# Row maxima of the second query tile: one VectorE instruction over two PSUM banks, and the pieces moved ahead of a pair's weighted sums

**Trace summary.** One profiled execution on the slowest core, in us unless ns is written; L12 is line 12 of the kernel. 1 busy time (PEld: TensorE's weight loads), 2 busy tenths in 40 slices (PEclk: granted clock), 3 DMA queues, 4 the chain that ended last, 5 costly groups with the idle time before them and its releaser, 6 DMA issues.

```text
span 279.1 us, 6017 instructions; the slowest of 8 cores (276.1 to 279.1 us)
## 1 busy us (share of the span) xinstructions
PE 259.3 (93%) x2292; PEld 199.7 (72%) x2292; DVE 178.2 (64%) x514; ACT 131.7 (47%) x295; POOL 43.2 (15%) x110
## 2 busy tenths in 40 slices
PE   7999999999989999999799989899999999879893
PEld 7988887879876788866488868675556454447782
DVE  0445579534767566887458996448977889952223
ACT  2377145962325762216751045564557554347520
POOL 5001200016000052000044531031111101120100
PEclk9999999999999999999999999999999999999998
DMA  5999111398860227700019820439200000000001
GB/s 119 349 215 190 71 33 46 93 195 193 133 113 1 75 71 145 127 0 2 0 29 205 153 40 2 115 115 186 43 4 2 2 2 2 0 4 4 2 0 38
DMA packets 15820, 21.76 MB, mean 78 GB/s; under 512 B 3056, under 2 KB 14064, under 8 KB 15408
## 3 DMA queue, kind: packets, MB, share of 16 engines
q1 hardware_dynamic: 15792, 21.38, 35.0%
HBM read 15.48 MB, written 3.80 MB: 69 GB/s over the span
## 4 chain that ended last, share of the span: by engine, by line
PE 66%; DVE 13%; SPq 6%; issue 5%; DMA 5%; ACT 4%; POOL 0%; DVEq 0%; ACTq 0%; POOLq 0%
PE ps L1176 23%; PE ps L1250 18%; PE ps L1364 7%; PE ps L1318 6%; DMA mask<-in_need_row 5%; PE ps L1348 5%; DVE ps L982 3%; PE ps L1308 2%; PE ps L1168 1%; SPq L616 1%; PE ps L1344 1%; DVE stat L1043 1%; DVE y L1041 1%; DVE yh L1049 1%; ACT relu L823 1%
## 5 line engine op out<-in xcount | busy, mean ns | idle before, releaser
L1250 PE MATMUL ps<-wd,hT 128*128 128x256 f32 x256 | 58.1, 380 | 0.0
L1176 PE MATMUL ps<-xT,wall 128*128 128x512 f32 x192 | 51.8, 415 | 0.7 <-DVE mxp L982 0.6
L1250 PEld LDWEIGHTS ps<-wd,hT 128*128 128x128 f32 x256 | 48.0, 190 | 6.2
L982 DVE CUSTOM_DVE_ANT_0 ps<-ps,mask 128x512 f32<-128x512 f32 x64 | 43.5, 702 | 2.8 <-PE ps L1318 2.6
L1176 PEld LDWEIGHTS ps<-xT,wall 128*128 128x128 f32 x192 | 35.9, 189 | 8.6 <-DVE mxp L982 0.9
L895 ACT ACTIVATE pr<-ps 128x512 f32<-128x512 f32 (+3 forms) x64 | 28.2, 498 | 19.9 <-PE ps L1348 19.6
L1318 PE MATMUL ps<-K,Q 128*128 128x512 bf16 (+1 forms) x64 | 24.7, 388 | 2.6 <-DVE mxp L982 0.9
L1348 PE MATMUL ps<-Q,K 128*128 128x128 bf16 (+6 forms) x384 | 26.2, 206 | 0.0
L1086 DVE TENSOR_REDUCE mxp<-ps 128x1 f32<-128x512 f32 x32 | 21.6, 689 | 6.8 <-PE ps L1318 6.3
L1176 PE MATMUL ps<-wall,xT 128*128 128x264 f32 (+1 forms) x132 | 24.7, 324 | 0.8 <-ACT moe L833 0.5
L1348 PEld LDWEIGHTS ps<-Q,K 128*128 128x128 bf16 x384 | 22.0, 98 | 4.4
(11 more groups left out here) (124 smaller groups left out, 379.1 us busy)
## 6 DMA issues: line engine op xcount, KB each, us to landing
k_parts_d<-parts SPq DMA_DIRECT2D x8, 384.0 KB, 3.1
K<-k_parts_d SPq DMA_DIRECT2D x4, 768.0 KB, 9.0
raw_x<-in_xT SPq DMA_DIRECT2D x8, 256.0 KB, 6.4
K<-ones SPq DMA_DIRECT2D x4, 512.0 KB, 5.9
K<-k_parts_d SPq DMA_DIRECT2D x4, 512.0 KB, 11.6
raw_u<-in_up_w SPq DMA_DIRECT2D x4, 256.0 KB, 6.4
wd<-in_down_w SPq DMA_DIRECT2D x1, 1024.0 KB, 8.6
x<-in_x SPq DMA_DIRECT2D x2, 512.0 KB, 8.0
```

The source lines that it names most:

```text
L982: return nc.vector.tensor_tensor_reduce(scores, scores, mask[:, first:first + w], 1.0, LOWEST, ALU.add, ALU.max, dst)
L1176: mm = nc.tensor.matmul(dst, lhs(a, k), rhs(b, k), start=(n == 0), stop=(n == 3 * len(chunks) - 1))
L1250: mm = nc.tensor.matmul(ps[:, bank_of(ring), 0:D], hid[:, i, P * j:P * j + P], wd[:, i, :], start=(i == 0), stop=(i == IC - 1))
```

**Starting point.**

| | us |
|---|---|
| measured, median of 3 (range) | 282.19 (281.92 to 283.31) |
| profiled execution, span of the slowest of 8 cores | 279.1 |
| PE busy | 259.3 (93%) |
| DVE busy | 178.2 (64%) |
| ACT busy | 131.7 (47%) |
| PE and DVE busy, 195 to 205 us | 9.63 and 8.86 of 10 |
| PE and DVE busy, 225 to 235 us | 9.68 and 9.04 of 10 |
| PE and DVE busy, 235 to 245 us | 8.96 and 9.27 of 10 |

**Computes.**

```python
def _L0_attn_ref(x, Wq, Wk, Wv, Wo):          # HEADS = 16, HEAD_DIM = 16
    Q = split_heads(x @ Wq.T); K = split_heads(x @ Wk.T); V = split_heads(x @ Wv.T)
    scores = jnp.einsum('bhqd,bhkd->bhqk', Q, K) / jnp.sqrt(jnp.float32(HEAD_DIM))
    scores = jnp.where(causal, scores, jnp.float32(-jnp.inf))
    attn = jax.nn.softmax(scores, axis=-1)
    out = jnp.einsum('bhqk,bhkd->bhqd', attn, V)
    return out.transpose(0, 2, 1, 3).reshape(b, s, HIDDEN) @ Wo.T

x = x + 0.5 * _L0_ffn_ref(_layernorm(x, axis=-1), ...)
x = x + _L0_attn_ref(_layernorm(x, axis=-1), Wq, Wk, Wv, Wo)
x = x + 0.5 * _L0_ffn_ref(_layernorm(x, axis=-1), ...)
```

**Patch.** A piece of the late maxima (phases 1 and 2) is now one head over 1024 scores: two matmuls into banks 2 and 3 and one VectorE instruction over both. It writes the head's maximum straight into `mcol`, so the small reductions over two halves are gone for these phases. The next piece's matmuls wait until that one instruction is done with both banks. The turn of a group's maxima (`mturn`) goes to bank 0 in place of a slot of the ring, two (whole) pieces after its group. The stretch is issued by pairs of steps: two scores, then the piece (or a projection), then the two sums.

```diff
-TURN_LATE = 5
+TURN_LATE = 2
...
-    early, late = maxima(0), maxima(1) + maxima(LATE)
+    early, late = maxima(0), maxima(1, LATE)
...
+    def pair(*what):
         nonlocal done
+        for e in range(done, min(done + RUN, len(steps))):
+            add(("s", e))
+        for e in what:
+            if isinstance(e, int):
+                feed(late, e, "max1")
+            elif e[0] == "early":
+                feed(early, len(early), "max0")
+            else:
+                add(e)
+        if done >= LAG:
+            for e in range(done - LAG, done - LAG + RUN):
+                sums(e)
+            between(done - LAG + RUN - 1)
+        done += RUN
...
-    for j in range(TC):
-        values(end, (j,))
-        score(1)
-        feed(late, 1, "max1")
-    while late:
-        score(1)
-        feed(late, 1, "max1")
-    score(len(steps) - done + LAG)
+    for j in range(0, TC, 2):
+        pair(("v", end, j), 1, ("v", end, j + 1))
+    while done < len(steps) + LAG:
+        pair(1)
...
-        elif e[0] == "mturn" and e[1] == 0:
+        elif e[0] == "mturn":
             banks[e] = (0,)
+        elif e[0] == "max1":
+            banks[e] = (2, 3)
...
-                    dst = mxp[:, f, h, k:k + 1]
-                    last = masked_max(scores, CH * k, CH, dst) if f == LATE else nc.vector.tensor_reduce(dst, scores, AX.X, ALU.max)
+                    first, last = BANKS[event]
+                    scores = ps[:, first:last + 1, :].rearrange("p b s -> p (b s)")
+                    dst = mcol[:, f, h:h + 1]
+                    last = masked_max(scores, 0, HALF, dst) if f == LATE else nc.vector.tensor_reduce(dst, scores, AX.X, ALU.max)
...
-                    nc.tensor.matmul(ps[:, bank_of(event), :], Q[0:r, 1, h, :], K[2 * (f - 1) + k][0:r, h, :], start=True,
-                                     stop=True).then_inc(max1_full, 1)
+                    for k, bank in enumerate(BANKS[event]):
...
+                        mm = nc.tensor.matmul(ps[:, bank, :], Q[0:r, 1, h, :], K[2 * (f - 1) + k][0:r, h, :], start=True, stop=True)
+                    mm.then_inc(max1_full, 1)
```

More of the change, by code:

```diff
@@ L96, in make_order, with maxima, turned @@
     add = order.append
-    def maxima(f):
+    def maxima(*phases):
         steps, pieces, turns = [], 0, []
[L101 to L117, removed]
+        def turned(f, g):
+            steps.append(("mturn", f, g))
             if f == LATE:
                 steps.append(("scale_first", g))
+        for f in phases:
+            early = f == 0
+            for s, g, j in itertools.product(range(2 if early else 1), range(NG), range(G)):
+                steps.append(("max", G * g + j, s) if early else ("max", f, G * g + j))
+                pieces += 1
+                while turns and turns[0][0] <= pieces:
+                    turned(*turns.pop(0)[1:])
+                if (s or not early) and j == G - 1:
+                    steps.append(("top", f, g))
+                    if f == LATE:
+                        steps.append(("factor", g))
+                    turns.append((pieces + (TURN_AFTER if early else TURN_LATE), f, g))
+        for at, f, g in turns:
+            steps += [("pause", f)] * (at - pieces)
+            turned(f, g)
             pieces = at
         return steps
-    early, late = maxima(0), maxima(1) + maxima(LATE)
+    early, late = maxima(0), maxima(1, LATE)
     def feed(rows, n, kind):
@@ L217, in make_order @@
     done = 0
-    def score(n):
-        nonlocal done
[L222 to L241, removed]
@@ L243, in make_order @@
-    end = NC - 1
[L244 to L260, removed]
-    feed(late, 1, "max1")
-    add(("turn", "b", end, 1))
@@ L263, in make_order, with sums @@
-    score(2)
-    feed(late, 1, "max1")
[L265 to L270, removed]
-    for j in range(TC):
-        values(end, (j,))
-        score(1)
-        feed(late, 1, "max1")
-    while late:
-        score(1)
-        feed(late, 1, "max1")
-    score(len(steps) - done + LAG)
+    def sums(i):
+        add(("pv", i))
+        f, g, kt = steps[i]
+        at = kt - first_key(f)
+        if at == TILES - 1:
+            add(("acc", f, g))
@@ new lines, in between @@
+    def between(i):
+        f, g, kt = steps[i]
+        at = kt - first_key(f)
+        if at == 1 and NG * f + g:
+            add(("accT", f - (g == 0), (g - 1) % NG))
+        elif (f, g, at) == (1, 0, 3):
+            add(("attT", 0))
+        elif (f, g, at) == (1, 0, 5):
+            add(("proj", 0))
+        elif (f, g, at) == (1, 1, 3):
+            add(("turn", "a", NC, 0))
+            statistics("a", NC)
+    def pair(*what):
+        nonlocal done
+        for e in range(done, min(done + RUN, len(steps))):
[12 more added lines that the diff above has]
+        done += RUN
@@ new lines, in make_order @@
+    end = NC - 1
+    pair(("v", end - 1, 0), ("norm", NT - 1), ("stats", "b", end, TC - 1), ("mean", "b", end))
+    pair(("v", end - 1, 1), ("root", "b", end), 1)
+    pair(("v", end - 1, 2), ("early",))
+    pair(("v", end - 1, 3), ("rows", "b", end), ("turn", "b", end, 0))
+    pair(("turn", "b", end, 1))
+    pair(1)
+    pair(("k", end, 0))
+    pair(("k", end, 1), ("k2", end, 0), ("k2", end, 1), ("stack", end))
+    for j in range(0, TC, 2):
+        pair(("v", end, j), 1, ("v", end, j + 1))
@@ L279, in make_order @@
+    while done < len(steps) + LAG:
+        pair(1)
+    assert not late
     first, second = NC, NC + 1
@@ L320, in psum_banks @@
 def psum_banks():
-    rings = {"up": (2, 3), "k": (2, 3), "max0": (2, 3), "max1": (2, 3), "mturn": (2, 3), "down": (4, 5), "v": (4, 5), "moe": (6, 7), "max0m": (6, 7)}
+    rings = {"up": (2, 3), "k": (2, 3), "max0": (2, 3), "down": (4, 5), "v": (4, 5), "moe": (6, 7), "max0m": (6, 7)}
     used = {2: 0, 4: 0, 6: 0, 8: 0}
@@ L399, in build @@
         route = tiny("route", [P, 2])
-        mxp = tiny("mxp", [P, PHASES, H, 2])
+        mxp = tiny("mxp", [P, H, 2])
         mcol = tiny("mcol", [P, PHASES, H])
@@ L581, in released, with last_of_group @@
             return v_done, TC * what[0] + what[1] + 1
+        def last_of_group(f, g):
+            return MAX1["max1", f, G * g + G - 1] + 1
         block = ctx.enter_context(nc.Block())
@@ L749, in _ @@
                     n = NG * t + g
-                    gp.wait_ge(top_ready, n + 1)
+                    if t:
+                        gp.wait_ge(max1_free, last_of_group(t, g))
+                    else:
+                        gp.wait_ge(top_ready, n + 1)
                     if n:
@@ L1079, in _ @@
                         v_.wait_ge(masks_ready, 2 + TILES)
-                    masked_max(ps[:, bank_of(event), :], CH * s, CH, mxp[:, 0, h, s:s + 1]).then_inc(max0_free, 1)
+                    masked_max(ps[:, bank_of(event), :], CH * s, CH, mxp[:, h, s:s + 1]).then_inc(max0_free, 1)
                 elif kind == "max1":
-                    f, h, k = what
+                    f, h = what
                     v_.wait_ge(max1_full, MAX1[event] + 1)
-                    scores = ps[:, bank_of(event), :]
-                    dst = mxp[:, f, h, k:k + 1]
-                    last = masked_max(scores, CH * k, CH, dst) if f == LATE else nc.vector.tensor_reduce(dst, scores, AX.X, ALU.max)
+                    first, last = BANKS[event]
+                    scores = ps[:, first:last + 1, :].rearrange("p b s -> p (b s)")
+                    dst = mcol[:, f, h:h + 1]
+                    last = masked_max(scores, 0, HALF, dst) if f == LATE else nc.vector.tensor_reduce(dst, scores, AX.X, ALU.max)
                     last.then_inc(max1_free, 1)
-                elif kind == "top":
+                elif kind == "top" and what[0] == 0:
                     t, g = what
[L1090 to L1094, removed]
+                    v_.wait_ge(max0_free, max(n for e, n in MAX0.items() if e[1:] == (G * g + G - 1, 1)) + 1)
+                    nc.vector.tensor_reduce(mcol[:, t, G * g:G * g + G], mxp[:, G * g:G * g + G, :], AX.X, ALU.max).then_inc(top_ready, 1)
                 elif kind == "mturn":
@@ L1132, in _ @@
                     group = slice(G * g, G * g + G)
-                    v_.wait_ge(top_ready, NG * LATE + g + 1)
+                    v_.wait_ge(max1_free, last_of_group(LATE, g))
                     link(nc.vector.tensor_tensor(m_both[:], mcol[:, 1, group], mcol[:, LATE, group], ALU.max))
@@ L1309, in _ @@
                 elif kind == "max1":
-                    f, h, k = what
+                    f, h = what
                     if MAX1[event] == 0:
                         pe.wait_ge(q_stacked[1], Q_STACK)
-                    if event == ("max1", LATE, 0, k):
-                        pe.wait_ge(k_stacked[2 + k], K_STACK)
-                        pe.wait_ge(ones_loaded[2 + k], 16)
                     bank_free(event)
                     r = PARTS if f == LATE else P
-                    nc.tensor.matmul(ps[:, bank_of(event), :], Q[0:r, 1, h, :], K[2 * (f - 1) + k][0:r, h, :], start=True,
```

(7 more changed lines are left out.)

**Effect.** Change in run time: +2.2%.

The changed kernel took 288.20 us (median, 287.69 to 289.12), the kernel before 282.27 us beside it: ratio 1.0223, 95% interval 1.0188 to 1.0258. It is 6 us slower. The profiled execution of the slowest core spans 285.9 us.

A forecast was written before the change was run, and what follows sets the result against it. It took TensorE and VectorE, both nearly full from 187 to 245 us, as the bound; small gains per piece plus some 0.5 us from fewer Exp waits made about 1.5 us, giving 280.7 us, range 276.8 to 284.8 us.

The forecast's parts named there:

- VectorE saves some 5 us of work: Late maxima: one wide instruction of 1.23 or 1.25 us replaces two of 0.689 or 0.705 us, saving some 5 us.
- TensorE and VectorE are both nearly full, and the chain passes between them: From 187 to 245 us both engines were taken as nearly full, with the chain passing between them.
- The loop takes 1.92 us without a mask, 1.99 us with it: Late maxima through banks 2 and 3: 0.64 + 1.23 + 0.05 = 1.92 us unmasked, about 1.99 us masked.
- It replaces pairs of 1.93 to 2.03 us, so about 1.5 us is gained: Late maxima: 13 unmasked pieces gain 0.0 to 0.1 us each, sixteen masked about 0.04; with Exp waits about 1.5 us.
- TensorE gains 0.15 us a pair from sums back to back, and the small VectorE work hides in the gaps: Pairs of steps: about 0.15 us less TensorE time each; VectorE's small work mostly fits its 0.7 us wait for matmuls.
- Some 0.5 us comes from fewer waits for Exp in the first pairs: First pairs of the stretch: fewer waits for Exp were to save some 0.5 us.
- The other side: Unhidden hand-overs or small VectorE work: loops of 2.2 us, 28 pieces lose about 0.15 us each, 286 us; slower by over 0.5%: 0.24.

The follow-up runs named there:

- both edits: Changed kernel with maxima by halves, each bank released by itself, and three other bank 0 uses one pair later: 281.4 us, ratio to before 0.9978.
- the halves alone: Changed kernel with each head's maxima as two VectorE instructions over 512 scores, each bank released by itself: 283.3 us, ratio to before 1.0067.

**Why the prediction was wrong.**

The main cause of the 6 us is that late maxima are now handed between TensorE and VectorE over both banks at once, so that neither works on one bank while the other engine has the second. With one instruction a bank, each bank handed over by itself, and nothing else changed, the kernel took 283.3 us, 4.9 us less than the changed one's 288.2. The second cause, nearly as large, is a new queue for bank 0: with three other uses of that bank one pair of steps later and nothing else changed it took 284.5 us, 3.7 us less. With both undone and the new order kept, it took 281.4 us (ratio to before 0.9978, 0.9945 to 1.0012). With only the joint hand-over put back to that, at the same two instructions a head, it took 288.8 us (ratio 1.0258); with the joint hand-over and one instruction over 1024 scores, 284.5 us. Over the eleven groups of heads that the profiles time, the changed kernel took 86.7 us, with bank 0's other uses moved 82.7, and with the hand-over bank by bank as well 77.7 us on a core that TensorE's pause (last section) hardly touches: 4.0 us by bank 0, of which 0.7 is a shorter piece at half clock, and 5.0 by the hand-over.

- **VectorE saves some 5 us of work.** Right: one instruction over 1024 scores took 1.22 and 1.23 us, against an estimate of 1.23 and 1.25 us. But the saved time turned into idle time: 16.9 us ahead of these instructions, against 6.8 and 2.8 us ahead of the reductions without and with a mask before.
- **TensorE and VectorE are both nearly full, and the chain passes between them.** Only in part: before the change the chain from 190 to 250 us lay for 64% in TensorE's products for maxima, scores and sums and for 11% in the reductions. It was TensorE's work that set the pace, with waits for VectorE's maxima of 1.6 us in 4 places; after, they were 7.4 us in 15.
- **The loop takes 1.92 us without a mask, 1.99 us with it.** Right for the bare loop: 1.92 us from one reduction to the next (195.99 to 197.91) and 2.00 us masked (213.54 to 215.54).
- **It replaces pairs of 1.93 to 2.03 us, so about 1.5 us is gained.** This is the term that was mis-sized, and with it the sign. I read the pace before from a pair of phase 1 and from twelve masked heads and held it to be the pace everywhere. In phase 0 the diagonal makes scores and sums narrow (in the trace from 128 down to 20 columns), and its last group of four pairs took 7.00 us before, 1.75 us a pair; it took 7.75 us after, as the loop has a floor that doesn't shrink with TensorE's work. In the three groups from phase 1's third on, the kernel before took 23.30 us, 1.94 us a pair, and the changed one 25.11 us, 2.09 us a pair.
- **TensorE gains 0.15 us a pair from sums back to back, and the small VectorE work hides in the gaps.** TensorE's saving couldn't show, since the loop and not TensorE set the pace. With alternating banks and the same order, phase 0's last three groups took 23.77 us against 25.41 before, 0.14 us less a pair, but the three groups from phase 1's third on took 23.60 against 23.30. So the saving shows in one phase only, and that it comes from the order of the sums is not shown. The small work hides in part: a group of four masked loops took 8.41 us, not 8.0, as the turn's copy and a scaling stand between two maxima.
- **Some 0.5 us comes from fewer waits for Exp in the first pairs.** It didn't come: from the first scores to the first group's copy of the sums the kernel before took 11.91 us and the changed one 12.05 us, on all cores within 0.02 us.
- **No term for bank 0.** The late turns went there, where the attention transpose and the transpose of the projected rows are issued in the same pair. TensorE waited 1.38 and 1.45 us until VectorE had ended a maximum and copied the turn. With these uses issued one pair later and nothing else changed the kernel took 284.5 us, and the two groups of heads concerned fell by 2.04 and 1.23 us. Both times the order list has the turn and the transpose in one pair, and I had not laid them beside each other.
- **No term for the clock.** TensorE's busy share from 195 to 205 us fell from 9.63 to 7.45 of 10 us, and later, at about 250 us, every core had a piece at half clock (granted 0.50, 1.2 GHz), two cores twice as long; before, two of 8 had one. Its price is read from the kernel with both edits: the same group took 4.75 us on a core at full clock, 6.03 with one such piece and 6.92 with two. That is 1.3 to 2.2 us on the cores of the changed kernel. It is argued from different cores and not from a run that changed the clock alone. The Trainium skill ("TensorE: Matmul & The Clock Gate", section "A second HAM failure mode: psum-queue depth-cycling") tells of a kernel in which small idle times between groups of matmuls, as it cycles through banks, make the clock swing between its levels; the traces bear this out only in part. Pieces at 0.50 and small waits both became more frequent with the change. But with both edits, where TensorE's waits for maxima are back to 1.9 us on one core, against 7.4 with the change and 1.6 before it, all 8 cores had such a piece too. On the changed kernel's slowest core the clock fell at about 248 us, during a wait of 1.68 us for ScalarE's copy of a group's sums. What makes it fall stays open.
- **The other side was named and priced too low.** I gave 286 us for loops of 2.2 us; the bare loops were shorter than that, and the rest came from bank 0 and from a pace before that was faster than I held it to be.

The hand-over can't simply be dropped: the Trainium skill ("PSUM — Partial Sum Buffer", section "PSUM bank collisions raise a hardware error") says that the chip neither arbitrates nor stalls when TensorE writes a bank that VectorE reads, but raises an error, so such accesses are to be guarded by semaphores, bank by bank. No run here lets them meet.

**What to carry to other kernels.**

When one instruction spans both buffers of a ring, the ring has a depth of one: add the producer's and the consumer's time with their hand-overs, and compare that sum with the shortest pace of the loop it goes into, phase by phase, not with the pace of its fullest part. By this reasoning the larger instruction pays only where that sum stays below, or where a third and fourth bank are free, which no run here tried. When work is moved to another bank, list what else uses that bank in the same steps; here it was worth more than 3 us and was mended by moving three events by one pair.

**What the runs showed that I had not expected.**

TensorE can stand still inside a step without any wait that the profile shows. In the kernel with both edits, core 1:

```profile
197.22 0.28 PE L1373 MATMUL ps<-pr,V 128*17 128x128 f32 x1
200.52 1.05 PE L1373 MATMUL ps<-pr,V 128*17 128x128 f32 x15 [3.02 <-issue]
```

After the first matmul of a weighted sum it paused for 3.02 us, in no wait that the profile shows, on core 6 for 2.75 us and on core 7 for 0.49 us at the same place. It followed the loading of the last keys, for which the DMA queues were busy up to about 196 us on core 1, and the clock was at 0.50 from about 200 us on. With the halves alone, four cores paused there too, for 1.92 to 2.74 us. The group took 7.58 us on core 7 and 12.87 on core 1. I read it as late arrival of instructions, which is not shown: no run tried it. It does show why the kernel with both edits, whose stretch took 77.71 us on core 7 against 80.14 before, is no faster than before by the slowest core: on core 1 the stretch took 81.90 us.

The order of pairs brings a wait of its own: TensorE's waits for ScalarE's copy of the sums were 3.4 us in 6 places, against 1.8 us in 2 before, and with both edits still 4.1 us in 6 on core 1. The tighter pairs reach the next group's first sum before the last one's has been copied out.
